# Pass one half a batch nearer to pass two, and query runs loaded by type

### Which function is being tuned?

```python
q, k, v = heads(ln(x) @ Wq + bq), heads(ln(x) @ Wk + bk), heads(ln(x) @ Wv + bv)
att = where(causal, einsum('bhqd,bhkd->bhqk', q, k) * scale, -inf)
y = einsum('bhqk,bhkd->bhqd', softmax(att), v)
attc = einsum('bhqd,bhkd->bhqk', qc, kc) * scale
y = y + einsum('bhqk,bhkd->bhqd', softmax(attc), vc)
x = x + tanh(g_xattn) * (y @ Wp + bp)
# expert layer
idx, gate = argmax(softmax(x @ Wr + br)), max(softmax(x @ Wr + br))
x = x + tanh(g_ffn) * gate * (relu(ln2(x) @ W1[idx] + b1[idx]) @ W2[idx] + b2[idx])
```

### Which lines change?

The loop now does halves 2b+2 and 2b+3 of pass one in `body(b)`, both of batch b+1, and two halves stand ahead of the loop instead of three. The wait for the load of batch b+1 stands at step 0. `max_T`, `shift1` and `shift2` of half 2b+1 are in `body(b)` at k = 1 and those of half 2b+2 at k = 5. SyncE issues the shifts of half 2b+1 ahead of load(b+2) and those of half 2b+2 behind it. `load` itself waits for the written pieces; load(1) comes ahead of the pieces of chunk 2. The two smaller query runs are each moved in two transfers, one for each type, with the rows as outermost dimension; a load has 11 transfers instead of 9.

```diff
-        NLQ, NLK = 3, 6
+        NLQ, NLK = 5, 6
             def load(b):
+                sp.wait_ge(s_pw[b // 2], 16 * 6)
...
                 for to, skip, n in RUNS:
-                    if n == 3:
-                        src = q_scr[b].rearrange("r h t -> r (h t)")
-                    else:
-                        src = q_scr[b, 0:NR].rearrange("(y i d) h t -> y i d (h t)", y=2, i=3)[:, 0:n].rearrange(
-                            "y i d f -> y (i d) f")
-                    rows = 2 * D * n + (2 * NS if n == 3 else 0)
-                    sp.dma_start(QQ[to:to + rows, b % RING].rearrange("r h t -> r (h t)"), src).then_inc(s_ldq, 16)
+                    sides = [(0, NR + 2 * NS)] if n == 3 else [(3 * D * y, D * n) for y in range(2)]
+                    for at, rows in sides:
+                        sp.dma_start(QQ[to:to + rows, b % RING].rearrange("r h t -> r (h t)"),
+                                     q_scr[b, at:at + rows].rearrange("r h t -> r (h t)")).then_inc(s_ldq, 16)
+                        to += rows
...
+            load(1)
             write_pieces(2)
-            load(1)
-            for c in range(1, nchunk - 1):
-                sp.wait_ge(s_pw[c], 16 * 6)
+            shifts(0, 0, 0)
             load(2)
-            shifts(0, 0, 0)
+            shifts(1, 0, 1)
             write_pieces(3)
...
-            body(0, False, True, True)
-            for b in range(1, 6):
-                body(b, True, True, True)
-            body(6, False, True, True)
+            shifts(2, 1, 0)
+            for b in range(1, B):
+                shifts(2 * b + 1, b, 1)
+                if b + 2 < B:
+                    sp.wait_ge(s_stt, 8 * b)
+                    load(b + 2)
+                if b + 1 < B:
+                    shifts(2 * b + 2, b + 1, 0)
...
-                    if p1a and k < 4:
-                        pass1(2 * b + 3, b + 1, 1, k)
-                    if p1b and k >= 4:
-                        if k == 4:
-                            pe.wait_ge(s_ldq, 16 * NLQ * (b + 3))
-                            pe.wait_ge(s_ldk, 16 * NLK * (b + 3))
-                        pass1(2 * b + 4, b + 2, 0, k - 4)
+                    if p1:
+                        if k == 0:
+                            pe.wait_ge(s_ldq, 16 * NLQ * (b + 2))
+                            pe.wait_ge(s_ldk, 16 * NLK * (b + 2))
+                        pass1(2 * b + 2 + k // 4, b + 1, k // 4, k % 4)
...
-                    if p1a and k == 1:
-                        max_T(2 * b + 2)
+                    if cur and k == 1:
+                        if not prev:
+                            pe.wait_ge(s_n2, 1)
+                        max_T(2 * b + 1)
...
-                        max_T(2 * b + 3)
+                        max_T(2 * b + 2)
```

More of the change, by code:

```diff
@@ L300, in score_banks @@
         def score_banks(hf, j):
-            if isinstance(hf, int) and hf < 3:
+            if hf < 2:
                 g = 4 * hf + j
@@ L392, in _ @@
             sp.wait_ge(s_kcw, 16)
-            sp.wait_ge(s_pw[0], 16 * 6)
             load(0)
@@ L397, in _ @@
             write_pieces(1)
+            load(1)
             write_pieces(2)
-            load(1)
-            for c in range(1, nchunk - 1):
-                sp.wait_ge(s_pw[c], 16 * 6)
+            shifts(0, 0, 0)
             load(2)
-            shifts(0, 0, 0)
+            shifts(1, 0, 1)
             write_pieces(3)
-            shifts(1, 0, 1)
-            sp.wait_ge(s_pw[3], 16 * 6)
             sp.wait_ge(s_io, 4)
             sp.dma_start(xs_scr[E * STRIDE:NSLOT], zrow[:]).then_inc(s_xsz, 16)
-            def body(b, ld, m0, m1):
-                if ld:
+            shifts(2, 1, 0)
+            for b in range(1, B):
+                shifts(2 * b + 1, b, 1)
+                if b + 2 < B:
                     sp.wait_ge(s_stt, 8 * b)
                     load(b + 2)
-                if m0:
+                if b + 1 < B:
                     shifts(2 * b + 2, b + 1, 0)
-                if m1:
-                    shifts(2 * b + 3, b + 1, 1)
-            body(0, False, True, True)
-            for b in range(1, 6):
-                body(b, True, True, True)
-            body(6, False, True, True)
             for dst, src in ((w1, a["w1"].rearrange("e p f -> p e f")),
@@ L691, in body @@
                         o_copy(2 * b - 1)
-                    if m and k == 1:
-                        shift1(2 * b + 2)
+                    if cur and k == 1:
+                        shift1(2 * b + 1)
                     if prev2 and k == 2:
@@ L698, in body @@
                     if m and k == 5:
-                        shift1(2 * b + 3)
+                        shift1(2 * b + 2)
                     if cur and k == 6:
@@ L722, in _ @@
             shift1(0)
-            shift1(1)
             body(0, False, False, True, True)
@@ L984, in place, with body @@
                     dve.tensor_copy(slot[:, buf(b)], slot_f[:]).then_inc(s_rt, 1)
-            def body(b, prev3, prev2, prev, p1a, p1b):
+            def body(b, prev3, prev2, prev, cur, p1):
                 for k in range(NP):
@@ L991, in body @@
                             place(b - 3, n)
-                    if (p1a and k < 4) or (p1b and k >= 4):
-                        reduce(2 * b + 3 + k // 4, k % 4)
+                    if p1:
+                        reduce(2 * b + 2 + k // 4, k % 4)
                     if prev and k == 0:
@@ L999, in body @@
                         z_norm(b - 2)
-                    if p1a and k == 1:
-                        shift2(2 * b + 2)
+                    if cur and k == 1:
+                        shift2(2 * b + 1)
                     if prev and k == 3:
@@ L1005, in body @@
                         logits(b - 2)
-                    if p1a and k == 5:
-                        shift2(2 * b + 3)
+                    if p1 and k == 5:
+                        shift2(2 * b + 2)
                     if prev and k == 7:
                         x1(b - 1)
-                    if (p1a and k == 3) or (p1b and k == 7):
-                        maxima(2 * b + 3 + k // 4)
+                    if p1 and k in (3, 7):
+                        maxima(2 * b + 2 + k // 4)
                     if prev3 and k == 1:
@@ L1021, in body @@
                             choose(b - 2, n)
-            for hf in range(3):
+            for hf in range(2):
                 for j in range(4):
@@ L1029, in _ @@
                 split(nchunk - 1, (hf,))
+            split(nchunk - 1, (2,))
             dve.wait_ge(s_io, 6)
@@ L1039, in _ @@
             body(2, False, True, True, True, True)
-            for b in range(3, 6):
+            for b in range(3, 7):
                 body(b, True, True, True, True, True)
-            body(6, True, True, True, True, False)
-            body(7, True, True, True, False, False)
+            body(7, True, True, True, True, False)
             body(8, True, True, True, False, False)
@@ L1200, in pass2 @@
                 else:
-                    pe.wait_ge(s_red, 2 * (9 + g) + 2)
+                    pe.wait_ge(s_red, 2 * (6 + g) + 2)
                 if k % 4 == 0:
@@ L1289, in counts, with body @@
                 pe.matmul(total, ones_bf[:], onehot[:, 1, :], start=False, stop=True).then_inc(s_rkp, 1)
-            def body(b, prev3, prev2, prev, cur, p1a, p1b):
+            def body(b, prev3, prev2, prev, cur, p1):
                 for k in range(NP):
@@ L1319, in body @@
                     if prev2 and k == 2:
-                        if p1a:
-                            pe.wait_ge(s_n2, 2 * b + 3)
+                        if cur:
+                            pe.wait_ge(s_n2, 2 * b + 2)
                         elif prev:
@@ L1329, in body @@
                             pe.wait_ge(s_zT, b - 1)
-                        elif p1a:
-                            pe.wait_ge(s_n2, 2 * b + 3)
+                        elif cur:
+                            pe.wait_ge(s_n2, 2 * b + 2)
                         o_T(2 * b - 1)
@@ L1342, in body @@
                         else:
-                            pe.wait_ge(s_n2, 3)
-                        max_T(2 * b + 3)
+                            pe.wait_ge(s_n2, 2)
+                        max_T(2 * b + 2)
                     if cur and k in (5, 6):
@@ L1347, in body @@
                     if prev and k == 6:
-                        if p1a:
-                            pe.wait_ge(s_n2, 2 * b + 4)
+                        if p1:
+                            pe.wait_ge(s_n2, 2 * b + 3)
                         else:
@@ L1357, in _ @@
             pe.wait_ge(s_one, 16 * RING)
[L1358 to L1361, removed]
+            pe.wait_ge(s_ldq, 16 * NLQ)
+            pe.wait_ge(s_ldk, 16 * NLK)
+            for hf in range(2):
                 if hf == 1:
@@ L1365, in _ @@
                 for j in range(4):
-                    pass1(hf, hf // 2, hf % 2, j)
+                    pass1(hf, 0, hf, j)
                     if hf and j == 1:
```

(10 more changed lines are left out.)

### What does the profiler show before the change?

One profiled execution on the slowest core, in us unless ns is written; L12 is line 12 of the kernel. 1 busy time (PEld: TensorE's weight loads), 2 busy tenths in 40 slices (PEclk: granted clock), 3 DMA queues, 4 the chain that ended last, 5 costly groups with the idle time before them and its releaser, 6 DMA issues.

```text
span 358.4 us, 8601 instructions
## 1 busy us (share of the span) xinstructions
PE 241.7 (67%) x3119; PEld 176.4 (49%) x3119; DVE 206.5 (58%) x676; ACT 145.1 (40%) x249; POOL 113.4 (32%) x168
## 2 busy tenths in 40 slices
PE   1876626150799198498498497599995304999990
PEld 0442324130577165365365364465663204999990
DVE  3899908430777259259259268368434450566761
ACT  2545405000256145055155154155762202778760
POOL 6498941100100103003303304204534620254543
PEclk9995855655589679679679799589997555899997
DMA  6205748244205106005114113100791152223310
GB/s 184 28 16 176 151 150 189 71 104 128 70 6 112 41 11 115 30 19 109 55 27 104 54 39 98 48 4 5 238 318 36 44 162 76 62 79 107 90 47 10
DMA packets 37745, 30.58 MB, mean 85 GB/s; under 512 B 11512, under 2 KB 33789, under 8 KB 36872
## 3 DMA queue, kind: packets, MB, share of 16 engines
q1 hardware_dynamic: 35624, 26.34, 28.6%
q0 software_dynamic: 1504, 3.17, 2.7%
q10 hardware_dynamic: 576, 0.53, 0.5%
HBM read 19.91 MB, written 10.18 MB: 84 GB/s over the span
## 4 chain that ended last, share of the span: by engine, by line
DMA 27%; PE 25%; DVE 17%; SPq 16%; issue 7%; POOL 4%; DVEq 2%; ACT 1%; POOLq 0%; ACTq 0%
DMA QQ<-q_scr 18%; SPq L367 8%; PE ps_all L1186 4%; PE ps_all L1242 4%; PE ps_all L1219 3%; PE ps_all L1399 3%; DMA QQ<-shift 3%; SPq L357 3%; SPq L376 2%; DVE top L856 2%; DVE w L814 2%; DVE probs L797 2%; DMA probs<-xs_scr 2%; DMA xs_scr<-rcd,slot 2%; PE ps_all L1408 2%
## 5 line engine op out<-in xcount | busy, mean ns | idle before, releaser
L856 DVE TENSOR_REDUCE top<-ps_all 128x7 f32<-128x448 f32 x128 | 73.3, 618 | 70.5 <-PE ps_all L1190 69.7
L662 ACT ACTIVATE probs<-ps_all 128x896 f32<-128x896 f32 x64 | 58.5, 916 | 78.5 <-PE ps_all L1211 77.6
L1186 PE MATMUL ps_all<-K,QQ 100*64 100x128 bf16 (+3 forms) x512 | 52.7, 319 | 52.3 <-DMA QQ<-q_scr 39.5
L1186 PEld LDWEIGHTS ps_all<-K,QQ 100*64 100x64 bf16 x512 | 26.8, 136 | 62.6 <-DMA QQ<-q_scr 40.9
L531 POOL TENSOR_TENSOR y_sb<-yn 128x128 f32<-128x128 f32 x16 | 7.3, 456 | 129.6 <-DVE yn L886 129.6
L1219 PE MATMUL ps_all<-QQ,K 100*64 100x256 bf16 (+3 forms) x512 | 37.9, 259 | 13.2 <-DVE shift L876 13.2
L595 POOL DMA_INDIRECT out<-probs x23 | 22.6, 983 | 39.4 <-DVE probs L1100 37.8
L1219 PEld LDWEIGHTS ps_all<-QQ,K 100*64 100x64 bf16 x512 | 22.6, 121 | 24.7 <-DVE shift L876 13.5
L1190 PE MATMUL ps_all<-causal,ident_bf 128*64 128x128 bf16 x256 | 33.9, 260 | 0.0
L1211 PE MATMUL ps_all<-ident_bf,causal 128*64 128x128 bf16 x256 | 31.0, 240 | 0.0
L1085 DVE TENSOR_TENSOR probs<-ps_all,cols 128x512 f32<-128x512 f32 x23 | 15.9, 692 | 23.6 <-PE ps_all L1399 23.1
(11 more groups left out here) (172 smaller groups left out, 447.4 us busy)
## 6 DMA issues: line engine op xcount, KB each, us to landing
QQ<-q_scr SPq DMA_DIRECT2D x8, 416.0 KB
q_scr<-w SPq DMA_DIRECT2D x16, 192.0 KB, 2.9
probs<-xs_scr SPq DMA_DIRECT2D x23, 129.0 KB, 2.1
QQ<-q_scr SPq DMA_DIRECT2D x8, 256.0 KB
w<-in_w SPq DMA_DIRECT2D x1, 2048.0 KB, 10.1
k_scr<-w SPq DMA_DIRECT2D x8, 192.0 KB, 4.4
K<-k_scr SPq DMA_DIRECT2D x8, 192.0 KB
x_sb<-in_x SPq DMA_DIRECT2D x4, 256.0 KB, 4.3
```

The lines of the kernel that those rows point to most:

```text
L662: act.activation(probs[:, k, :].rearrange("p (a t) -> p a t", a=2)[:, :, 0:BW], pb(2 + 2 * (k % 2), 2).rearrange("p (a t) -> p a t", a=2)[ ...
L856: dve.tensor_reduce(top[:, j, 7 * i:7 * i + 7], pb(at[i])[:, 0:BW].rearrange("p (g k) -> p g k", k=64), AX_X, ALU.max).then_inc(s_red, 1)
L1186: pe.matmul(pb(bank)[rows, col:col + 64 * (u + 2)], q[:, 64 * u:64 * u + 64], k[:, 0:64 * (u + 2)], start=(col == 0), stop=False, skip_gro ...
```

### How fast was the old version?

| what | value |
|---|---|
| time, median of 3 runs | 362.25 us (361.81 to 362.64) |
| time of the profiled execution / its span | 360.27 / 358.4 us |
| PE, DVE, ACT, POOL busy | 241.7, 206.5, 145.1, 113.4 us |
| chain of waits, by engine | DMA 27%, PE 25%, DVE 17%, SPq (SyncE issuing) 16% |
| chain, the largest line | DMA QQ<-q_scr 18% |
| matmuls of pass one (L1186) | busy 52.7 us, idle before them 52.3 us, 39.5 of it until DMA QQ<-q_scr |
| window 185.40 to 201.70 us | PE busy 10.46 us, granted clock 0.97 |
| window 201.70 to 210.80 us | PE busy 9.09 us, granted clock 0.68 |

### Did it help?

Change in run time: -12.6%.

The changed kernel takes 316.92 us (315.46 to 318.10, 4 runs) against 362.44 us (361.81 to 364.20): a ratio of 0.8735, 95% interval 0.8686 to 0.8785. The profiled execution took 317.39 us with a span of 315.7 us; before they were 360.27 and 358.4 us.

A forecast was written before the change was run, and what follows sets the result against it. The load of the next batch, not an engine, was taken to bound the attention loop: 362.25 - 33 (five batches) - 15 (front) + 4 (batch 6) = 318 us, with 8 chances in 10 between 308 and 332 us.

The forecast's parts named there:

- What bound the kernel: Attention loop: the next batch's load binds, not an engine; TensorE stands 5.65 us a batch, tail on 1 to 2 DMA engines.
- What the order does to the loop: Loop: the load has until the next batch begins, so a batch falls from 25.45 to 18.9 us, 33 us saved over five.
- The landing: End of each load: query runs cut by type should spread and land about 3.5 us after the last issue, not 10.72.
- The front: Ahead of the loop: waits of 11.01 us for load(1) and 9.54 us for a shift mostly go, 15 us saved.
- The cost at the end: Batch 6, which no load held: four steps of pass one move there and cost 4 us.
- The other side: Loop: query runs don't spread, the shift stands behind them, 27.3 us a batch, near 366 us; chance of slower 0.03.

### Why was the prediction right, and where its steps were off?

The forecast was 318 us, range 308 to 332; 316.92 us was measured. The main cause of the outcome is the cut of the two smaller query runs: with the cut alone and nothing else changed, the kernel took 329.4 us against 362.9, 33.5 of the 45.5 us. The rest came from the new order of SyncE's issues ahead of the loop; the new order inside the loop gave nothing measurable. That the sum came within 1.1 us is in part luck, as two wrong terms cancelled. For batches 1 to 6 it had 29 us (33 from five batches of the loop, less 4 in batch 6) and for the front 15; 21.2 us (25.8 less 4.6) and 20 to 24 us came, and 2.2 us were lost behind batch 6, which it didn't have.

- **What bound the kernel.** Said: TensorE stands 5.65 us in each batch until the last query run has landed, and most of the tail of a load runs on 1 to 2 of 16 DMA engines. Right. With the cut alone the tail behind the last issue went from 10.72 to 7.34 us in one batch, and the wait from 6.2 to 2.9 us on average. From the other side it is as large: with the new order but the query runs in their old form the kernel took 353.1 us, 36.2 us above the changed one. The Trainium skill, page "DMA: Bandwidth & Descriptors", section "Why a DMA increments its semaphore by 16 and not by 1", says that a transfer is split over as many engines, at most 16, as divide the slowest dimension of both its access patterns; the old source began with two, and the 1 to 2 tenths agree (14% of 16 engines over 6.3 us). No run here tells the new outermost dimension from the larger number of transfers.
- **What the order does to the loop.** Said: with a whole batch of time for the load, a batch falls from 25.45 to 18.9 us. Wrong in its cause. The new order alone left batches 1 to 6 at 147.0 us (145.9 before) with five waits of 31.0 us in all (31.2 before). With the cut, the new order in front and the old order in the loop they take 124.0 us, as in the changed kernel (124.7), and that kernel took 315.7 us. Half a batch closer is worth nothing measurable. The traces show why: the load now waits behind the shift of half 2b+1 and is issued 7.0 to 9.0 us into the batch, so what it gained in deadline it lost in start. With that shift issued by ScalarE, so that the load starts with the batch, the kernel took 334.4 us, as the shift then landed in the midst of the load, 5.0 to 6.2 us after its issue.
- **The landing.** Said: 3.5 us after the last issue. Mis-sized: the sixteen engines were busy 75% over the 10.8 us in which a load moved, and the shift of half 2b+2, which the next batch waits for, landed 4.4 to 6.3 us after its issue. In one batch it is 7.4 us to the first shift, 1.3 for it, 7.8 for the load's issue, 0.6 and 4.4 for the shift behind it, 21.5 us, where the forecast summed 18.8. From the load's first issue to that landing it is 12.8 us in this batch and 13.6 in the one before, against 10.3 forecast.
- **A path the forecast left out.** It had the shift of half 2b+2 wait for the load's issue alone. In two of the five batches VectorE makes it later than that: in one, its `shift2` is done 14.6 us into the batch, 0.6 us of issue and 6.3 us of landing follow, and the batch takes 21.7 us all the same. Three transfers fewer in each load left the five waits at 11.5 us and the kernel at 316.5 us: there too `shift2` released the shift, 2 us after the load's last issue.
- **The front.** Said: 15 us, since two waits mostly go, that for load(1) and that for the first shift behind load(2). The wait for load(1) has left the chain; shifts still stand in it with 3.23 and 5.00 us, where there was one with 9.54 us. 20 to 24 us came, by an end of batch 0 at 83.8 to 88.0 us in executions with the same front and 107.6 before. The granted clock there was higher, 0.75 to 0.84 against 0.70; what part of the gain that is, no run shows. Both parts act: the cut alone ends batch 0 at 100.3 us, the order alone at 98.5, cut and new order in front (old order in the loop) at 87.9. Moving the first shift ahead of load(2), and load(1) ahead of the pieces of chunk 2, for which load(2) no longer waits either, is worth 13.7 us on top of the cut (329.4 to 315.7).
- **The cost at the end.** Said: 4 us for half of pass one, now in batch 6. Batch 6 alone went from 16.07 to 20.62 us, 4.6 us, with a wait in it. Batch 1 has lost its wait in return: it took 24.5 us before, 20.3 us with the cut and the old order in the loop, and 18.3 us in the changed kernel. So this move is a trade.
- **The other side.** The fear was that the query runs would not spread and the shift would stand behind them, at 27.3 us a batch and near 366 us in all. By its own terms that sum is 361 us (362.25, plus five times 1.9, plus 4, less 15). They spread; without the cut the case came in part, five batches of 24.3 to 27.3 us, and the kernel was still faster than before by its front (353.1 us).

### What carries over to other kernels?

A transfer that looks large and cheap can end on two of sixteen engines: read the DMA row to the end of the transfer, and look at the outermost dimension of both sides before moving a deadline. When a load is given more time, ask what releases its issue: here a later deadline with a later start bought nothing (31.2 and 31.0 us of waits). And price a small transfer by what else is moving when it is issued: here 8 KB took 4.4 to 7.3 us beside larger transfers, on either queue. In front of the loop, putting it ahead of a load that wasn't needed yet, and another load ahead of writes that could wait, was worth 13.7 us.

### What did the runs show of the hardware?

- A shift (the row maxima of half a batch, on their way to pass two) is two transfers of 8 KB. Issued with the DMA engines quiet it was no wait at all. The timeline of the changed kernel has SyncE through with four of them at 155.27 us, and step 4 of pass two, which needs the last two, starting at 157.22 us with no idle time noted, so they landed in under 2 us:

```profile
140.60 14.67 SPq L381 DMA_DIRECT2D QQ<-shift  x4
...
157.22 0.38 PE L1207 MATMUL ps_all<-QQ,K 100*64 100x256 bf16 x4
```

- Issued while a load moved, a shift took 4.4 to 6.3 us on SyncE's queue and 5.0 to 7.2 us on ScalarE's, with no gain from the other queue (319.9 us against 316.9). Beside the 2 MB of expert weights it took 7.3 us.
- Issuing the shift of half 2b+1 on ScalarE's queue, so that SyncE starts the load 8 us earlier in the batch, made the kernel 17 us slower (334.4 us): that shift then fell into the load in five batches (8.3 us over batches 1 to 6) and beside the expert weights in the last (7.8 us). A transfer isn't free for its neighbours even where nobody waits for it.
- The clock pays back part of a shorter wait: in the loop, 107.6 to 237.4 us before and 83.8 to 187.9 us after, the granted clock was 0.82 and 0.90, and TensorE's busy time for nearly the same matmuls (1559 and 1562) 97.8 and 91.1 us.
